# Value projection at the head of a step, and the transposes of keys, e and 1/z moved between other products

## What was changed

For c > 0 the whole value projection V(n) stands at the head of the step, ahead of `values(n-1)`. The transposes of keys and e move into `values(n-1)`, behind the first pair's products. The transpose of 1/z goes to the first half of bank `bk_t` instead of `bk_u`, and now waits until ScalarE has copied keys and e (`ke_ready`); the wait for the values state (`hv_ready`) moves behind the ok products. On ScalarE the copy of keys and e moves ahead of the square of the output, and `v_tok` is copied after 1/z. In steps 1 to 3, where the state update reads `ke` itself, ScalarE's copy first waits until that update is done (`hv_done`). For c = 0 the order on TensorE stays, except that the wait for `ke_ready` comes before the transpose of 1/z.

```diff
--- before.py
+++ after.py
@@ -647,6 +647,12 @@
                     act.wait_ge(ow_ready, HG * n)
                 act.activation(gate[:, :], projected_gate(n), ACT.Tanh, scale=0.5).then_inc(tanh_ready, 1)
 
+            def copy_keys(n):
+                act.wait_ge(ke_done, n + 1)
+                j = 0 if n % NC < NC - 1 else 1
+                act.activation(ke[:, j:, :, :], bk_t[:, GM * j:].rearrange("p (j a t) -> p j a t", a=PAIRS, t=P),
+                               ACT.Copy).then_inc(ke_ready, 1)
+
             def square_o(n):
                 act.wait_ge(ov_done, n + 1)
                 act.activation(ow[:, :, :], bk_ov[:, :, :], ACT.Square).then_inc(sq_ready, 1)
@@ -667,6 +673,10 @@
                 if n >= 2:
                     o_high(n - 2)
                 split_high(*EARLY_IN_STEP.get(n, []))
+                if c:
+                    if n <= SPLIT_FROM:
+                        act.wait_ge(hv_done, updates(*divmod(n - 1, NC)) + 1)
+                    copy_keys(n)
                 if n >= 1:
                     square_o(n - 1)
                 if c == 0:
@@ -676,14 +686,14 @@
                     for a in range(PAIRS):
                         copy_states(g, a)
                     split_high(*AT_JUNCTION.get(n, []))
-                act.wait_ge(ke_done, n + 1)
-                j = 0 if c < NC - 1 else 1
-                act.activation(ke[:, j:, :, :], bk_t[:, GM * j:].rearrange("p (j a t) -> p j a t", a=PAIRS, t=P),
-                               ACT.Copy).then_inc(ke_ready, 1)
-                copy_unit("V", n, v_tok[:, :, :].rearrange("p h v -> p (h v)"))
+                    copy_keys(n)
+                if c == 0:
+                    copy_unit("V", n, v_tok[:, :, :].rearrange("p h v -> p (h v)"))
                 act.wait_ge(rz_done, n + 1)
-                act.activation(rz[:, :, :], bk_u[:, 0:GM].rearrange("p (h m) -> p h m", h=HG), ACT.Copy)\
+                act.activation(rz[:, :, :], bk_t[:, 0:GM].rearrange("p (h m) -> p h m", h=HG), ACT.Copy)\
                     .then_inc(rz_ready, 1)
+                if c:
+                    copy_unit("V", n, v_tok[:, :, :].rearrange("p h v -> p (h v)"))
                 if n >= SPLIT_FROM:
                     if c < NC - 1:
                         act.wait_ge(ke_ready, n + 1)
@@ -1305,7 +1315,22 @@
                         mm = pe.matmul(out_bank, e_tok[:, a, :], v, start=True, stop=True)
                 mm.then_inc(hv_done, 1)
 
-            def values(n):
+            def turn_keys(n):
+                t = slice(n % NC * P, n % NC * P + P)
+                if n >= 2:
+                    pe.wait_ge(oT_lo_ready, n - 1)
+                elif n:
+                    pe.wait_ge(ke_ready, n)
+                    pe.wait_ge(rz_ready, n)
+                if n % NC < NC - 1:
+
+                    for a in range(PAIRS):
+                        pe.transpose(bk_t[:, P * a:P * a + P], kT[:, a, t], ident)
+                for a in range(PAIRS):
+                    mm = pe.transpose(bk_t[:, 256 + P * a:256 + P * a + P], eT[:, a, t], ident)
+                mm.then_inc(ke_done, 1)
+
+            def values(n, between=lambda: None):
                 g, c = divmod(n, NC)
                 pe.wait_ge(unit_read_act, read_count("V", n))
                 if c:
@@ -1329,6 +1354,8 @@
                     for e in range(2):
                         mm = pe.matmul(bk_ov[:, 2 * a + e, :], ep[:, e, a, :], v_tok[:, 2 * a + e, :],
                                        start=False, stop=(e == 1))
+                    if a == 0:
+                        between()
                 mm.then_inc(ov_done, 1)
 
             def turn_o(n):
@@ -1389,9 +1416,9 @@
                         if g:
                             transposed("S", g, a)
                 if c:
-                    by_token("V", n, range(KT // 2))
+                    by_token("V", n)
                 if n >= 1:
-                    values(n - 1)
+                    values(n - 1, (lambda: turn_keys(n)) if c else lambda: None)
                 if c == 0:
                     for kind in projections(g):
                         for a in range(PAIRS):
@@ -1406,37 +1433,23 @@
 
                     pe.wait_ge(z_ready, 2)
                     pe.wait_ge(g_added, 4 * KT)
-                if n >= 2:
-                    pe.wait_ge(oT_lo_ready, n - 1)
-                elif n:
-                    pe.wait_ge(ke_ready, n)
-                if c < NC - 1:
-
-                    for a in range(PAIRS):
-                        pe.transpose(bk_t[:, P * a:P * a + P], kT[:, a, t], ident)
-                for a in range(PAIRS):
-                    mm = pe.transpose(bk_t[:, 256 + P * a:256 + P * a + P], eT[:, a, t], ident)
-                mm.then_inc(ke_done, 1)
-
                 if c == 0:
+                    turn_keys(n)
                     if n:
                         pe.wait_ge(ep_ready, 2 * n)
                     score_products(t)
                 if c == 0:
                     turn_states(g)
 
-                by_token("V", n, range(KT // 2 if c else 0, KT))
-
-                if c:
-                    pe.wait_ge(hv_ready, 2 * updates(g, c))
-                else:
+                if c == 0:
+                    by_token("V", n)
                     pe.wait_ge(inverted, PAIRS * (g + 1))
+                pe.wait_ge(ke_ready, n + 1)
                 for a in range(PAIRS):
-                    mm = pe.transpose(bk_u[:, P * a:P * a + P], zT[:, a, t], ident)
+                    mm = pe.transpose(bk_t[:, P * a:P * a + P], zT[:, a, t], ident)
                 mm.then_inc(rz_done, 1)
 
                 pe.wait_ge(qk_ready, 2 * (n + 1))
-                pe.wait_ge(ke_ready, n + 1)
                 if c == 0:
                     pe.wait_ge(hk_first, g + 1)
                 else:
@@ -1453,6 +1466,8 @@
                                        start=False, stop=(e == 1))
                 mm.then_inc(ok_done, 1)
                 pe.wait_ge(rz_ready, n + 1)
+                if c:
+                    pe.wait_ge(hv_ready, 2 * updates(g, c))
                 if c < NC - 1:
                     for a in range(PAIRS):
                         mm = pe.matmul(bk_u[:, 256 + P * a:256 + P * a + P], k_tok[:, a, :], e_tok[:, a, :],
```

## The computation

```python
z = cumlogsumexp(s, axis=time); g_t = exp(z_{t-1} - z_t); p_t = exp(s_t - z_t)
hk = hk * g_t[None, :] + k_t[:, None] * p_t[None, :]     # keys state, 64 x 64 a head
ok = q_t @ hk                                            # ok_t
pv = softmax(ok)
hv = hv * g_t[:, None] + p_t[:, None] * v_t[None, :]     # values state, 64 x 128 a head
o  = pv_t @ hv                                           # ov_t
o  = o * rsqrt(mean(o**2) + eps) * w * silu(x @ Wg);  y = o @ Wo
x  = layernorm(x + y);  x = layernorm(x + fwht(silu(x @ W1.T) * (x @ W3.T)) @ W2.T)
```

## The kernel as it stood

| | before |
|---|---|
| median of 3 runs | 617.4 us (616.88 to 617.52) |
| the profiled execution, its own time | 616.61 us |
| span of its slowest core | 614.5 us |
| TensorE matmul busy | 601.2 us (98% of the span) |
| VectorE busy | 383.2 us (62%) |
| ScalarE busy | 253.8 us (41%) |
| GpSimd busy | 177.6 us (29%) |
| TensorE's share of the chain that ended last | 94% |
| granted TensorE clock, mean of the slowest core | 0.997 |

### Profiler output for the unedited kernel

One profiled execution on the slowest core, in us unless ns is written; L12 is line 12 of the kernel. 1 busy time (PEld: TensorE's weight loads), 2 busy tenths in 40 slices (PEclk: granted clock), 3 DMA queues, 4 the chain that ended last, 5 costly groups with the idle time before them and its releaser, 6 DMA issues.

```text
span 614.3 us, 8324 instructions; the slowest of 8 cores (612.8 to 614.5 us)
## 1 busy us (share of the span) xinstructions
PE 601.2 (98%) x3236; PEld 508.4 (83%) x3236; DVE 383.2 (62%) x661; ACT 253.8 (41%) x428; POOL 177.6 (29%) x135
## 2 busy tenths in 40 slices
PE   6999999999999999999999999999999999999996
PEld 4788888888888888888888888888887988888885
DVE  3898979797865656466773667736678542333334
ACT  4556643535423342535424355243634351333311
POOL 0000000000103350637415365334832661444301
PEclk8999999999999999999999999999999999999999
DMA  8736342330440330202122021301320432430001
GB/s 227 231 102 207 107 151 85 103 103 1 143 132 1 103 91 13 69 1 70 67 71 67 4 68 35 103 27 43 107 67 3 136 121 85 102 103 34 1 0 69
DMA packets 22134, 50.02 MB, mean 81 GB/s; under 512 B 1744, under 2 KB 10064, under 8 KB 21456
## 3 DMA queue, kind: packets, MB, share of 16 engines
q1 hardware_dynamic: 13264, 41.10, 21.9%
q10 hardware_dynamic: 8832, 8.39, 4.3%
HBM read 44.24 MB, written 5.24 MB: 81 GB/s over the span
## 4 chain that ended last, share of the span: by engine, by line
PE 94%; DVE 3%; DMA 1%; SPq 1%; issue 0%; ACT 0%; POOLq 0%; POOL 0%; DVEq 0%
PE bank L56 15%; PE bank L58 14%; PE bank L57 14%; PE bank L1278 5%; PE bk_ab L56 3%; PE bk_ab L58 3%; PE bk_ab L57 3%; PE bank L1283 2%; PE bk_ov L1330 2%; PE bk_ok L1452 2%; PE bk_ov L58 2%; PE bk_ov L57 2%; PE bk_ov L56 2%; PE bk_ab L1348 2%; PE bk_ok L56 2%; PE bk_ok L57 2%
## 5 line engine op out<-in xcount | busy, mean ns | idle before, releaser
L490 POOL TENSOR_TENSOR pack_lo<-stage,pack_hi 128x1024 fp32r<-128x1024 f32 x49 | 116.3, 2398 | 301.7 <-ACT pack_hi L546 280.7
L546 ACT ACTIVATE pack_hi<-stage 128x1024 fp32r<-128x1024 f32 x66 | 67.1, 1048 | 30.5 <-PE bk_ov L58 28.2
L56 PE MATMUL bank<-pack_hi,x_hi 128*128 128x512 f32 x124 | 52.9, 426 | 0.0
L58 PE MATMUL bank<-pack_hi,x_lo 128*128 128x512 f32 x124 | 48.9, 394 | 0.0
L57 PE MATMUL bank<-pack_lo,x_hi 128*128 128x512 f32 x124 | 48.6, 392 | 0.0
L56 PE MATMUL bank<-x_hi,pack_hi 128*128 128x512 f32 x116 | 45.5, 392 | 0.0
L58 PE MATMUL bank<-x_hi,pack_lo 128*128 128x512 f32 x116 | 45.2, 390 | 0.0
L57 PE MATMUL bank<-x_lo,pack_hi 128*128 128x512 f32 x116 | 45.2, 389 | 0.0
L766 DVE TENSOR_TENSOR proj<-proj 128x1024 f32<-128x1024 f32 x32 | 37.7, 1220 | 0.0
L56 PE MATMUL bank<-ws_hi,pack_hi 128*128 128x512 f32 x88 | 34.3, 390 | 0.0
L58 PE MATMUL bank<-ws_hi,pack_lo 128*128 128x512 f32 x88 | 34.3, 390 | 0.0
(11 more groups left out here) (329 smaller groups left out, 1625.9 us busy)
## 6 DMA issues: line engine op xcount, KB each, us to landing
stage<-w SPq DMA_DIRECT2D x16, 512.0 KB, 3.9
stage<-wkv SPq DMA_DIRECT2D x12, 512.0 KB, 3.7
stage<-x_pre SPq DMA_DIRECT2D x11, 512.0 KB, 4.4
proj<-w2t ACTq DMA_DIRECT2D x4, 1024.0 KB, 6.3
w2f<-rows ACTq DMA_DIRECT2D x4, 1024.0 KB, 5.6
stage<-wg SPq DMA_DIRECT2D x8, 512.0 KB, 3.2
stage<-wo SPq DMA_DIRECT2D x8, 512.0 KB, 4.0
stage<-w2f SPq DMA_DIRECT2D x8, 512.0 KB, 3.8
```

What stands on the lines that cost most here:

```text
L56: pe.matmul(out, a_hi, b_hi, start=(start and n == 0), stop=False)
L58: last = pe.matmul(out, a_lo, b_hi, start=False, stop=(stop and n == len(terms) - 1))
L490: pool.tensor_tensor(lo[:, at], stage_of(name)[0][:, at], hi[:, at], ALU.subtract).then_inc(pack_ready, 1)
L546: act.activation(parts(name)[0][:, span(name)], raw[:, span(name)], ACT.Copy).then_inc(pack_hi_ready, 1)
```

## A guess before measuring

TensorE, busy for 98% of the span, was taken to bound the kernel. From 617.4 us, less 0.1 gained and plus 1.4 of new waits, came 618.7, said as 618.4 for possible absorption, range 616.8 to 619.8.

## Measured

The edit hardly moved the run time (+0.32%).

The changed kernel takes 619.07 us (median of 17 runs) against 617.16 us for the kernel before (17 runs): slower by a ratio of 1.0032, 95% interval 1.0024 to 1.0039, which is 2.0 us (1.5 to 2.4). Two of the changed kernel's runs (686.8 and 688.3 us) and one of the kernel before (655.1 us) ran in a slower state, with a lower granted clock on some cores, and are left out of the ratio. The time lies inside the range of 616.8 to 619.8, but the likeliest case named, within 0.2%, did not come true.

What follows compares the result with a forecast made beforehand.

Steps and rivals of the forecast that it cites:

- the likeliest case named: Whole kernel: time within 0.2% of the kernel before, chance 0.52, against 0.14 faster and 0.34 slower by over 0.2%.
- The change removes next to nothing that TensorE spends: Twelve steps with c > 0: one change between plain fp32 and split products falls away in each, gaining about 0.1 us.
- In steps 1 to 3 ScalarE may copy only after the state update: Steps 1 to 3: keys and e are copied only after the update, so TensorE waits at 1/z, 0.45 us a step.
- Its size, 0.45 us a step and 1.4 us in all: Steps 1 to 3: TensorE, through at 199.88, waits for `ke` until about 200.35, adding 1.4 us in three steps.
- Some of the stall may be absorbed: The added wait in steps 1 to 3 may partly be absorbed, so 618.4 us was said instead of 618.7.
- From step 4 on the second pair's products cover the copy: From step 4 on: the second pair's products and the update, about 1.5 us, cover the copy's 0.6 us.
- the square and 1/z follow under the ok products: ScalarE's square of the output and copy of 1/z run during the ok products, about 1.3 us; no wait expected.
- VectorE's chain to the softmax keeps its length: VectorE's work up to the softmax was claimed unchanged in length, with no time added to the sum.
- the longer projection at the head only gives slack: Head of the step: the longer value projection was claimed to give only slack, with no time added to the sum.
- The sum, 618.4 us: Whole kernel: 617.4 - 0.1 + 1.4 = 618.7 us, stated as 618.4 because some stall may be absorbed.
- The early term: Steps 1 to 3: the added wait for the copy of keys and e, 0.45 us a step, 1.4 us in three.
- The way to the other side: Twelve removed changes of kind cost about 0.15 us each: 1.8 us gained, stall half absorbed, 616.2 us; no separate chance.

## Afterwards

### Why the prediction was right or wrong

The change made the kernel 2.0 us slower (1.0032, interval 1.0024 to 1.0039), and two new stalls of TensorE are the cause. In steps 1 to 3 the copy of keys and e is held back behind the state update: 1.06 us net. In step 15 VectorE's chain from the value products over the inverse root to the softmax and the gated output ends too late: 0.50 us in the step and 0.23 us behind it. With those four steps put back to the old order, and the new order kept in the eight others, the time was that of before (ratio 1.0000, 0.9991 to 1.0010). These losses and a gain of 0.16 us elsewhere make 1.63 us; in the traces the rest lies in the first 17 us, where the change moves nothing, and its cause is open. The stretches below are means of the 8 cores between starts of TensorE's value scores, its last products of a step.

- *The change removes next to nothing that TensorE spends; gain about 0.1 us.* Right in kind, and small as it was said. From the value scores of step 4 to those of step 14, with eight steps in the new order, the stretch shrank from 190.22 to 190.06 us, 0.02 us a step of the new order; in steps 1 to 3, once their wait was taken away, it gave another 0.10.
- *In steps 1 to 3 ScalarE may copy only after the state update, and TensorE then waits for the copy ahead of 1/z.* The mechanism was right and shown: with a second buffer for keys and e, and so without the wait, these steps took 47.80 us instead of 48.96, with the order as changed.
- *Its size, 0.45 us a step and 1.4 us in all.* Right for two steps, and too large for the third. Steps 1 and 2 took 0.45 and 0.44 us longer, step 3 only 0.18: the last chunk of a group copies e alone, 0.39 us instead of 0.59, and the gap on TensorE is 0.20 us instead of 0.41. The three steps lost 1.06 us. The sum behind the 0.45 was loose: 199.6 + 0.1 + 0.59 is 200.29 and not 200.35, which gives 0.41, the gap that the starts show.
- *Some of the stall may be absorbed.* Wrong in these steps: TensorE is the bound there, and nothing gave a part of it back behind them (step 4 took 36.18 us before and after).
- *From step 4 on the second pair's products cover the copy, and the square and 1/z follow under the ok products.* Right: of the eight steps in the new order between step 4 and step 15 none grew.
- *VectorE's chain to the softmax keeps its length, and the longer projection at the head only gives slack.* This is the step that failed, and the sum had no term for it. It holds in the steps of the prediction's rows (steps 2 and 11), in which GpSimd works out the inverse root. In step 15 VectorE does it, ahead of the softmax, and the chain begins at the end of the value products, which the change moved 1.6 us later against the rest of the step. The softmax started 3.50 us after the 1/z transposes instead of 1.91. TensorE had 1.9 us between VectorE's start on the gated output and its own need of it, and was left with 0.5. With the last four operations of the root left out and the changed order kept, the step took 12.55 us instead of 13.06, and the stretch from there to the end 150.70 instead of 150.97, where the kernel before had 12.56 and 150.74. One row of the kernel before hinted at it: its only wait for the gated output, 0.3 us, was taken to stand in the steps, but it stands behind step 15, where VectorE has worked out a root too.
- *The sum, 618.4 us, 1.0 us above the kernel before.* The time was 619.07, against a before of 617.16. The early term was 0.3 us too large, the missing term for step 15 was 0.73 us, and an allowance of 0.3 us for absorption was taken off that wasn't there. The first and the last of these cancelled by luck, and the time stayed in the range because the range was 3 us wide. In the traces the terms add up to 1.63 us, which the interval of the timing holds.
- *The way to the other side, 0.15 us hidden in each change between plain and split products.* It didn't happen: eight steps gave 0.16 us together. With half of the stall, 617.4 - 1.8 + 0.7 is also 616.3 and not 616.2 us.

The eight operations of the root work on 128x5 elements, take 0.17 us each and start 0.20 us apart, while the subtraction `sm<-sm,row_max` on 128x256, from SBUF to SBUF like them, takes 0.42. So 51 times the elements cost two and a half times the time, and the length of this chain is set by the number of operations. The Trainium skill, page "VectorE: DVE Perf Modes", section "The TRN2 errata — SBUF-src ops pay a fixed extra latency per instruction", says that operations that read SBUF pay a fixed extra latency each, which many small tiles pay every time; these rows agree, 0.17 us for 5 elements a partition and 0.42 us for 256.

### What to carry to other kernels

Where one engine is busy all the time, moving its work wins no more than the gaps it closes, and every moved piece changes two distances: from a producer's start to its consumer, and from the moved-up end to whatever follows it. List both for each kind of step, above all the first, the last, and those where a condition selects another path; a typical step speaks only for itself. A buffer that is rewritten earlier needs a second copy, or the wait for its old readers lands on the critical path.

The Trainium skill, page "Perfetto Trace Analysis", section "Optimization Strategy", advises to find the gaps on the bounding engine and the semaphore behind each. In this case the recorded gaps held 0.5 us of the new losses and the starts of the same products in the two traces held 1.8, so compare starts.

### What was not expected of the hardware

Nearly all work of a core repeats to a few hundredths of a microsecond: the stretch from step 4 to step 14, 190 us long, spread by 0.04 us over the eight cores of the changed kernel. The scatter of the whole comes from the first microseconds: from the first instruction to the 1/z transposes of step 0 it was 174.9 to 177.8 us over the cores of all traces, and from the first product with `part_hi`, at 15 to 18 us, to these transposes 159.8 to 159.9. Busy times of core 5 by stretch, the kernel before and then the changed one (length, busy us of PE, PEld, DVE, ACT and POOL, then TensorE's granted clock, the DMA share and GB/s):

```profile
10.00:15.00 5.00, 4.91 (x20) 3.43 (x18) 3.44 (x6) 3.37 (x5) 0.00 (x0) 1.00 1.01 347
```

```profile
10.00:15.00 5.00, 5.00 (x15) 3.90 (x14) 2.11 (x4) 2.80 (x4) 0.00 (x0) 0.56 1.05 314
```

TensorE had waited for the first loaded operands, 2.67 us before and 4.33 us in the changed kernel, and its products of 512 columns then started 0.43 us apart, until 10.3 us in the one and until 14.2 us in the other; behind that they started 0.23 us apart. In the changed kernel the granted clock was 0.50 (1.2 GHz) in every microsecond from 8 to 14 us and 1.00 (2.4 GHz) from 15 us on; the 0.56 is the mean of a stretch mostly at the lower level. In the kernel before this core's granted clock reads 1.00 throughout, also where the products were 0.43 us apart, so there the clock record doesn't explain the spacing. A difference of 1 us between two single spans is therefore no evidence for a change, while 0.1 us in a later stretch is.
